# Four of the twelve query/key copies of an attention instance issued from ScalarE's queue

### Which function is being tuned?

```python
# attention block 1, softmax over the queries (axis 2)
q = jnp.einsum('bsd,hde->bhse', x, Wq) + bq[None, :, None, :]
k = jnp.einsum('bsd,hde->bhse', x, Wk) + bk[None, :, None, :]
scores = jnp.einsum('bhqe,bhke->bhqk', q, k) * scale
probs = jax.nn.softmax(scores, axis=2)
...
# attention block 2, softmax over the keys
q = (xa @ wq.T + bq).reshape(B, N, HEADS, HD).transpose(0, 2, 1, 3)
k = (xa @ wk.T + bk).reshape(B, N, HEADS, HD).transpose(0, 2, 1, 3)
s = jax.nn.softmax(jnp.einsum('bhqd,bhkd->bhqk', q, k) / np.float32(np.sqrt(HD)), axis=-1)
```

### What was edited?

For instances 0 to 3 SP skips the four copies of the query's high half and issues the other eight. ACT issues those four itself, behind the three activations that write the high half, and waits ahead of them for its own writes (`hi_set`) and for `qk_wide` to be free.

```diff
+ACT_ISSUES = (0, 1, 2, 3)
...
                             for s in slots:
+                                if (kind, o) == ("q", 0) and i in ACT_ISSUES:
+                                    continue
                                 for j in range(2):
...
                     last.then_inc(hi_set, 1)
+                    if i in ACT_ISSUES:
+                        z = i % 2
+                        if i < 2:
+                            act.wait_ge(wide_set[z], 2)
+                        else:
+                            act.wait_ge(full["at.s"], 6 * (i - 1))
+                        act.wait_ge(hi_set, i + 1)
+                        for s in SLOTS_HI["q"]:
+                            for j in range(2):
+                                act.dma_start(qk_wide[z][s::SLOTS, G * j:G * (j + 1), :].bitcast(f32),
+                                              qk_parts[32 * j:32 * j + 32, 0, :, :].bitcast(f32)).then_inc(wide_in[z], 16)
```

### Where does the old version spend its time?

The page is one execution under the profiler, slowest core; times in us unless marked ns, Lnnn a source line. Parts: engine busy times, 40 slices in busy tenths (PEclk is TensorE's granted clock), DMA queues, the critical chain, the costliest instruction groups (busy, mean ns, idle before and its releaser), DMA issues.

```text
span 385.6 us, 6936 instructions
## 1 busy us (share of the span) xinstructions
PE 343.6 (89%) x2472; PEld 270.5 (70%) x2472; DVE 242.7 (63%) x584; ACT 222.6 (58%) x499; POOL 92.7 (24%) x159
## 2 busy tenths in 40 slices
PE   5956999999999999798879899697979889999996
PEld 2413588888889988695647667564657568789996
DVE  0003778978698578479986988469884574534122
ACT  0102377889865858778487936679172843843331
POOL 0001351657535374300430131000000100202020
PEclk9996999999999999979979789877886999999999
DMA  8999230000000000440042604233100400000002
GB/s 303 408 401 305 83 110 3 2 0 3 0 2 3 3 0 2 122 108 18 1 122 66 181 3 107 59 86 82 45 2 3 115 14 3 2 0 2 0 3 80
DMA packets 11784, 27.50 MB, mean 71 GB/s; under 512 B 2744, under 2 KB 5448, under 8 KB 11240
## 3 DMA queue, kind: packets, MB, share of 16 engines
q1 hardware_dynamic: 9592, 25.08, 20.8%
q10 hardware_dynamic: 2160, 1.99, 1.5%
HBM read 16.69 MB, written 0.79 MB: 45 GB/s over the span
## 4 chain that ended last, share of the span: by engine, by line
PE 52%; DVE 15%; ACT 8%; DMA 8%; SPq 5%; issue 5%; POOL 3%; ACTq 2%; DVEq 0%; POOLq 0%
PE psum L1070 6%; DMA lr<-lrows 6%; PE psum L1319 5%; SPq L435 5%; PE psum L1061 5%; PE psum L1082 5%; PE psum L1257 4%; PE psum L1044 4%; PE psum L1327 4%; PE psum L1097 3%; DVE nrm L767 3%; ACT room L693 3%; DVE smax L898 3%; PE psum L1199 2%; DMA parts<-parts 2%
## 5 line engine op out<-in xcount | busy, mean ns | idle before, releaser
L898 DVE TENSOR_REDUCE smax<-psum 128x4 f32<-128x1024 f32 x48 | 57.2, 1215 | 10.3 <-PE psum L1082 10.1
L457 POOL TENSOR_TENSOR vareps<-moments,epsilon 128x2 f32<-128x2 f32 x36 | 7.0, 195 | 190.8 <-DVE moments L761 190.8
L1082 PE MATMUL psum<-parts 64*128 64x256 f32 x288 | 35.2, 341 | 18.6 <-DVE parts L877 4.8
L1044 PE MATMUL psum<-parts 128*128 128x256 f32 (+1 forms) x288 | 51.7, 329 | 0.2
L1082 PEld LDWEIGHTS psum<-parts 64*128 64x128 f32 x288 | 23.8, 204 | 35.1 <-issue 29.4
L693 ACT ACTIVATE room<-psum,smax 128x256 f32<-128x256 f32 x96 | 44.1, 502 | 2.7 <-DVE smax L898 2.4
L1044 PEld LDWEIGHTS psum<-parts 128*128 128x128 f32 x288 | 41.0, 190 | 4.9 <-issue 1.0
L1097 PE MATMUL psum<-room 128*128 128x512 f32 x64 | 32.5, 664 | 4.9 <-DMA room<-im 4.9
L1257 PE MATMUL psum<-room 128*32 128x256 f32 x384 | 28.7, 440 | 0.3 <-DVE room L909 0.3
L1061 PE MATMUL psum<-room,a_w 96*128 96x256 f32 x96 | 27.4, 444 | 1.1 <-ACT room L663 0.7
L1097 PEld LDWEIGHTS psum<-room 128*128 128x128 f32 x64 | 13.3, 216 | 21.2 <-issue 15.4
(11 more groups left out here) (155 smaller groups left out, 714.8 us busy)
## 6 DMA issues: line engine op xcount, KB each, us to landing
parts<-parts SPq DMA_DIRECT2D x96, 96.0 KB, 2.3
room<-im SPq DMA_DIRECT2D x8, 512.0 KB, 7.9
room<-im SPq DMA_DIRECT2D x4, 1024.0 KB, 18.6
room<-wl SPq DMA_DIRECT2D x2, 768.0 KB, 9.0
room<-cw ACTq DMA_DIRECT2D x8, 128.0 KB, 8.4
lw<-wl SPq DMA_DIRECT2D x4, 256.0 KB, 18.4
a_w<-w_a SPq DMA_DIRECT2D x2, 432.0 KB, 20.2
out<-os SPq DMA_DIRECT2D x4, 192.0 KB, 1.9
```

Source lines behind the costliest of these rows:

```text
L898: nc.vector.tensor_reduce(smax[:, q, u % 2, 4 * (u // 2):4 * (u // 2) + 4].rearrange("p (x r) -> p r x", x=2), slot(part, k).rearrange("p ...
L1044: last = mm(out_, stationary(x), moving(y), start=(n == 0), stop=(n == 2))
L1082: last = mm(s[:, at:at + N], qk_wide[z][rows_, stationary + 2 * g + x, P * t:P * (t + 1)], qk_wide[z][rows_, moving + 2 * g + x, :], start ...
```

### How long did it take before?

| | before |
|---|---|
| time, median of 3 runs | 385.81 us (383.94 to 387.09) |
| profiled execution: its time / its span | 387.79 us / 385.6 us |
| mean granted PE clock | 0.932 |
| busy: PE / DVE / ACT / POOL | 343.6 / 242.7 / 222.6 / 92.7 us |
| chain that ended last: PE / DVE / ACT / DMA / SP issue / ACT issue | 52% / 15% / 8% / 8% / 5% / 2% |
| the copies of L435 | 96 issues from SP, 96.0 KB each, 2.3 us to landing |

### Faster or slower?

The kernel now needs 2.4% more time.

The changed kernel took 395.97 us (median of 4 runs, 392.25 to 396.56) against 386.45 us (383.94 to 388.70): a ratio of 1.0244, 95% interval 1.0187 to 1.0301, or 9.4 us slower (0.0244 x 386.45). The span of the profiled execution grew from 385.6 to 394.1 us. Of these 8.5 us, 1.0 us stands ahead of anything that was changed: the first high-half write starts at 151.72 us instead of 150.70 us.

A forecast was written before the change was run, and what follows sets the result against it. No engine was taken as the limit for long: work passes between TensorE, DVE, ScalarE and the copies. 0.4 + 2.6 = 3.0 us, less 0.3 us slack: 385.8 + 2.7 = 388.5 us, range 384.8 to 391.5 us.

The forecast's parts named there:

- the copies bind at the first instance: Ahead of the first score matmuls, TensorE idles 2.26 us until the last of twelve copies lands; four fewer land 2.4 us earlier.
- an issue would cost ScalarE 0.65 us, 2.6 us for four: In ScalarE's own stream, each moved issue takes 0.65 us as in the kernel's opening: 2.6 us per instance, four times.
- TensorE would come 2.6 us later to the first scores, 0.4 us beyond the old wait: First instance: issues ahead of the normalised output delay TensorE some 2.6 us, using up its 2.26 us wait and adding 0.4.
- the second instance's delay would be mostly absorbed by ScalarE's idle time: Second and third instances: ScalarE's idle time mostly absorbs the issues' delay, and no score matmul waits for the copies.
- the fourth instance would cost 2.6 us on the path: After the fourth projection, ScalarE runs gapless into the softmax exponentials that release TensorE; 2.6 us of issues lie on the path.
- 0.3 us would be given back behind it: Behind the fourth instance's path, slack takes 0.3 us off the 3.0 us sum of the losses.

### Why was the prediction right in direction and wrong in size?

The main cause of the loss is that each issue takes ScalarE's own time. The four issues of an attention instance (one image's pass through one attention block) hold ScalarE 2.5 to 3.4 us, ahead of outputs that GpSimd and TensorE wait for. Holding ScalarE about as long with plain activations, with all copies still on SP, made the kernel 6.5 us slower (4.0 to 9.0); the change made it 9.4 us slower (7.2 to 11.6). In one profiled execution of each, the stretch that holds all the changed work, from the first to the fifth instance's write of the high half of queries and keys, took 85.14 us with the activations, 85.86 us with the change and 79.09 us before. The intervals of the whole times overlap, and what separates the two was not isolated.

**That the copies bind at the first instance** held, but the prediction priced the wait at its own 2.26 us. It also costs what follows: the granted clock was 0.60 and 0.55 of full speed in the 8 us behind it. With the four copies left out altogether (those scores then use zeros) the kernel was 4.6 us faster, and two groups of matmuls behind the scores took 1.57 and 1.95 us instead of 2.93 and 3.55 us, 2.96 us less. The Trainium skill, "TensorE: Matmul & The Clock Gate", Part 1, says that TensorE is throttled by default and that activity releases it. The granted clock in these rows agrees: 0.55 to 0.60 behind the wait, 1.00 in the same stretch without it.

**That an issue would cost ScalarE 0.65 us, 2.6 us for four,** was right for three instances: 2.49, 2.64 and 2.62 us. The second took 3.38 us, as one of its issues took 1.49 us. The Trainium skill, "DMA: Bandwidth & Descriptors", section "Issuing engines are not separate DMA queues", says that issuing from several engines saves only the time it takes to initiate a DMA, which it calls usually small beside the DMA. Here one issue, 0.6 us, is a quarter of the 2.4 us in which a copy lands from either queue. But the twelve issues of an instance follow each other on SP, 7.2 us (12 x 0.6), so in their sum they are the larger part.

**That TensorE would come 2.6 us later to the first scores, 0.4 us beyond the old wait,** was half right. The pause ahead of the matmuls behind the first instance's issues came as foreseen (they start 2.73 us later). The missed part is what the pause does: the granted clock was 0.60 in 158 to 162 us, those matmuls took 4.59 us instead of 3.06 us, and the scores were 2.18 us late.

**That the second instance's delay would be mostly absorbed by ScalarE's idle time** is the step that failed. That idle time absorbed little: with the second instance alone changed, ScalarE's issues took 3.18 us, and its first softmax exponential came 2.65 us later than before (17.81 us instead of 15.16 us after the first instance's write). Nothing was lost clear of noise (ratio 0.9993) because TensorE had slack. Its query transposes wait for these exponentials, and where they waited they started 1.98 or 1.99 us behind the first one; in the kernel before they started at 19.51 us without a wait, which leaves 19.51 - 15.16 - 1.99 = 2.4 us of slack, an estimate from these rows. ScalarE's delays add up in it. The first instance alone made the exponentials 2.05 us late, within the slack, and the transposes started at 19.20 us; the second alone used it up, and TensorE waited 0.19 us; both together made the exponentials 4.69 us late, and the transposes started at 21.84 us, 2.33 us later than before. TensorE was also there earlier, at 18.52 us, as the wait for the copies and the slow matmuls behind it were gone. So it stood 3.32 us and ran slowly again behind that (granted clock 0.64 in 176 to 184 us of the changed kernel). The first alone cost 0.9 us (-0.8 to 2.7), the two together 6.4 us (4.6 to 8.2), where the prediction had 0.4 us for the first and nothing for the second.

**That the fourth instance would cost 2.6 us on the path** was right in size: with ScalarE issuing at the last two of the four instances alone the kernel was 3.4 us slower, and the stretch from the fourth to the fifth high-half write grew from 25.32 to 28.69 us. The place was another: the prediction had the issues delay the exponentials and what they release. In the changed kernel TensorE stands 2.06 us at an earlier point of its list, where matmuls wait for the feed-forward's activations behind the issues, and those matmuls took 3.43 us instead of 2.05 us. What the third instance adds was not separated from the fourth.

**That 0.3 us would be given back behind it** had no row of its own, and no run here isolates it. The sum forecast was 0.4 + 2.6 - 0.3 = 2.7 us; measured, the first two instances cost 6.4 us and the last two 3.4 us.

### What carries over to other kernels?

An issue moved to a compute engine is work for that engine: follow what stands behind it in its list, as for any instruction of that length. Slack in a trace is there once for all delays that reach it: here 2.05 and 2.65 us met some 2.4 us of it, cost 0.9 us and nothing clear of noise alone, and 6.4 us together. And it shrinks when the change removes the wait that made it, as TensorE then comes earlier. Price a wait of TensorE with the slow stretch behind it; here that stretch cost more (2.96 us) than the wait (2.26 us).

### What did the runs show of the hardware?

Behind pauses of TensorE of 2.26 us (before) and 2.49 us (the change), the granted clock was 0.55 to 0.60 over stretches of 4 us; in the stretches behind like pauses in the other kernels (2.29 to 2.49 us) it was 0.50 to 0.79. An issue of a 96 KB copy on ScalarE's queue took between 0.48 and 1.49 us in the changed kernel, median 0.62 us, like SP's 0.60 us. Four issues at the second instance took 3.18 and 3.38 us in two other kernels as well; what makes them long there was not tried.
